# A four-layer transformer on eight cores: other priorities in the planner that orders the engines' work

### What is the reference?

```python
def block(x, c):                        # shapes (2, 512, 144), (2, 144)
    sh1, sc1, g1, sh2, sc2, g2 = split(silu(c) @ W_ada + b_ada, 6)
    h = norm(x) * (1 + sc1) + sh1
    q, k, v = heads(h @ W_qkv + b_qkv)  # 16 heads of 9; blocks 1 and 3 norm q and k
    o = softmax(q @ k.T * 9 ** -0.5) @ v
    x = x + g1 * (o @ W_proj + b_proj)
    h = norm(x) * (1 + sc2) + sh2
    mlp = gelu(h @ W1 + b1) @ W2 + b2   # block 2: the sum over experts of weight * this
    return x + g2 * mlp
```

### What does the change do?

No instruction is added or taken away from the steps; three things of the planner change, and two tables of numbers.

- `asked()`: a part that frees a bank of which none is spare has, beside its own urgency, that of the TensorE parts that wait for such a bank; it counts as urgent as the most urgent of them. The engines choose by `asked` instead of `urgent`.
- The second product of expert e (`fc2_a`) now depends on VectorE's sum of expert e - 1.
- The plan adds 0.09 us whenever TensorE changes between the kinds in `HALVES` and the others.
- `PARTS`, `LANDS` and `HEAD_START` get other numbers.

```diff
-    "mods": (("PE", 1.6), ("DVE", 0.6)), "gate": (("PE", 0.55), ("ACT", 0.3)),
-    "var": (("DVE", 0.75), ("POOL", 0.6)), "xn": (("DVE", 0.35),), "xT": (("PE", 0.3), ("ACT", 0.85)),
-    "qkv": (("PE", 0.75),), "qkv_tail": (("PE", 0.75), ("ACT", 0.9)),
-    "qkv_side": (("PE", 0.75),), "qkv_side_tail": (("PE", 0.75), ("ACT", 0.9)),
+    "mods": (("PE", 2.0), ("DVE", 0.6)), "gate": (("PE", 0.55), ("ACT", 0.3)),
+    "var": (("DVE", 0.75), ("POOL", 0.6)), "xn": (("DVE", 0.35),), "xT": (("PE", 0.27), ("ACT", 0.8)),
+    "qkv": (("PE", 0.75),), "qkv_tail": (("PE", 0.75), ("ACT", 0.7)),
+    "qkv_side": (("PE", 0.75),), "qkv_side_tail": (("PE", 0.75), ("ACT", 0.7)),
...
-    "max": (("PE", 0.23), ("DVE", 0.66)), "max_early": (("PE", 0.18), ("DVE", 0.52)),
+    "max": (("PE", 0.23), ("DVE", 0.66)), "max_early": (("PE", 0.23), ("DVE", 0.65)),
...
-    "exp": (("PE", 0.25), ("ACT", 0.57)), "pv": (("PE", 1.1),), "pv_early": (("PE", 0.85),), "pv_late": (("PE", 0.4),),
+    "exp": (("PE", 0.25), ("ACT", 0.57)), "pv": (("PE", 1.0),), "pv_early": (("PE", 0.55),), "pv_late": (("PE", 0.5),),
...
-    "oT": (("PE", 0.3), ("ACT", 0.55)), "proj": (("PE", 0.55), ("DVE", 0.65)),
-    "logits": (("PE", 0.25), ("DVE", 0.4), ("ACT", 0.25)), "route": (("DVE", 1.8),),
+    "oT": (("PE", 0.27), ("ACT", 0.45)), "proj": (("PE", 0.55), ("DVE", 0.65)),
+    "logits": (("PE", 0.5), ("DVE", 0.4), ("ACT", 0.25)), "route": (("DVE", 1.8),),
...
-LANDS = {"load": 12.0, "max_rows": 1.9, "rows_q": 2.2, "rows_k": 2.2}
+LANDS = {"load": 12.0, "max_rows": 1.3, "rows_q": 2.2, "rows_k": 2.2}
...
-    "rows_q": -15, "spread_d": 3, "spread_a": 3, "turn_k": 3, "split_q": -7, "heads_q": -15, "mods": -22, "gate": 36, "turn_early": -1,
-    "max_rows": 14, "fc1_last": 1, "fc1_a": 25, "fc1_b": 1, "inner": 1, "outer": 1, "fc2_a": 7, "fc2": 1, "add":
-    1, "xn": -2, "var": -6, "head_rstd_q": -10, "exp": -11, "pv": -17, "pv_early": -17, "pv_late": -17, "oT": 5, "proj": -9, "out_copy": -15,
-    "turn_late": -9, "max_split": 6, "qkv": -6, "qkv_tail": -6, "xT": 3, "split_k": 3,
+    "rows_q": -2, "spread_d": 3, "spread_a": 3, "turn_k": 3, "split_q": -15, "heads_q": -15, "mods": -14, "gate": 39,
+    "turn_early": -12, "max_rows": 14, "fc1_last": 1, "fc1_a": 29, "fc1_b": 10, "inner": 7, "outer": 11, "fc2_a": 12,
+    "fc2": -7, "add": 1, "var": 10, "head_rstd_q": -10, "exp": -9, "pv": -16, "pv_early": -17, "pv_late": -17, "oT": 9,
+    "proj": -11, "out_copy": -31, "turn_late": -17, "max_split": 16, "qkv": -9, "qkv_tail": 10, "max_late": 2,
+    "share": 18, "route": -8, "turn_out": 16, "logits": 4, "qkv_side_tail": 4, "xn": -1, "heads_k": -8, "qkv_side": 4,
 }
 HOP = 0.1
+SWITCH = 0.09
+HALVES = ("max", "max_early", "max_late", "max_rows", "exp", "rows_q", "rows_k", "turn_k", "spread_d", "spread_a")
...
             last_fc2 = put(("fc2", *s), (("fc2_a", *s), "PE"))
+            if e:
+                also((("fc2_a", *s), "PE"), (("fc2", l, t, e - 1), "DVE"))
...
+    frees = {name: [] for name in HELD}
+    for name, (_, kinds) in HELD.items():
+        frees[name] += [(kind, e) for kind, e in kinds.items() if e]
+    for kind, name in FREES.items():
+        frees[name].append((kind, PARTS[kind][-1][0]))
+
+    def asked(part):
+
+        banks = [name for name in HELD if not spare[name] and (part[0][0], part[1]) in frees[name]]
+        if part[0][0] in ("qkv_tail", "split_k") and part[0][0] == frees_wide(*part[0][1:3]) and not spare["WIDE"]:
+            banks.append("WIDE")
+        held_up = [urgent(p) for p in waiting["PE"] if holder.get(p[0][0]) in banks]
+        return max([urgent(part)] + held_up)
...
-                if best is None or urgent(part) > urgent(best):
+                if best is None or asked(part) > asked(best):
...
-            free_at[e] = now + length[best]
-            ending.append((now + length[best], len(order[e]), best))
+            took = length[best]
+            if e == "PE":
+                took += SWITCH * ((kind in HALVES) != halves)
+                halves = kind in HALVES
+            free_at[e] = now + took
+            ending.append((now + took, len(order[e]), best))
```

More of the change, by code:

```diff
@@ L397, in plan @@
     lines, idle = {}, {}
-    ending, now = [], 0.0
+    ending, now, halves = [], 0.0, True
     while any(waiting.values()) or ending:
```

### What did one profiled run look like?

How to read it: one execution, slowest core, us unless ns; L and a number is a source line. 1 busy time by engine, 2 the same in 40 slices (tenths; PEclk the granted TensorE clock), 3 DMA queues, 4 the chain that set the end, 5 groups by cost and what they waited for, 6 DMA issues and landing times.

```text
span 486.2 us, 11344 instructions; the slowest of 8 cores (478.1 to 486.2 us)
## 1 busy us (share of the span) xinstructions
PE 419.0 (86%) x4323; PEld 296.4 (61%) x4323; DVE 316.0 (65%) x854; ACT 252.1 (52%) x583; POOL 82.1 (17%) x102
## 2 busy tenths in 40 slices
PE   6769999999968699889987988969999997878665
PEld 3337656876746466567754744658787874736333
DVE  7684887675367668787548657885767554683531
ACT  6423767456734554557842744535667752425232
POOL 2343000005535520000101000000003600200200
PEclk8975999798998988999999997989999999997999
DMA  6122140600120600000030101000000110000000
GB/s 155 54 57 70 29 138 2 226 2 5 30 85 2 184 15 17 2 2 2 8 94 15 30 21 38 2 2 1 2 2 2 29 57 2 28 0 3 0 2 6
DMA packets 11787, 17.29 MB, mean 36 GB/s; under 512 B 2060, under 2 KB 10553, under 8 KB 11586
## 3 DMA queue, kind: packets, MB, share of 16 engines
q1 hardware_dynamic: 11735, 16.58, 11.7%
HBM read 8.64 MB, written 0.07 MB: 18 GB/s over the span
## 4 chain that ended last, share of the span: by engine, by line
PE 63%; DVE 16%; ACT 9%; issue 6%; DMA 2%; SPq 2%; POOL 1%; ACTq 0%; DVEq 0%; POOLq 0%
PE ps L903 10%; PE ps L886 8%; PE ps L828 8%; PE ps L866 8%; PE ps L829 8%; PE ps L966 6%; DVE mx L1218 6%; PE ps L810 3%; DVE hid L1335 3%; ACT probs L1045 3%; PE ps L979 2%; PE ps L982 2%; PE ps L913 1%; DMA k_rows<-k_flat 1%; DMA q_rows<-mx_moving 1%
## 5 line engine op out<-in xcount | busy, mean ns | idle before, releaser
L1218 DVE TENSOR_REDUCE mx<-ps 128x2 f32<-128x512 f32 (+3 forms) x212 | 137.2, 676 | 29.6 <-PE ps L866 27.6
L1045 ACT ACTIVATE probs<-ps 128x512 f32<-128x512 f32 x208 | 115.0, 590 | 56.0 <-PE ps L886 53.1
L866 PE MATMUL ps<-k_rows,q_rows 128*128 128x256 bf16 (+4 forms) x320 | 79.8, 329 | 11.5 <-DVE mx L1218 6.9
L886 PE MATMUL ps<-q_rows,k_rows 128*128 128x128 bf16 x832 | 76.3, 230 | 7.9 <-DMA q_rows<-mx_moving 3.7
L886 PEld LDWEIGHTS ps<-q_rows,k_rows 128*128 128x128 bf16 x832 | 58.5, 103 | 30.2 <-ACT probs L1045 11.2
L1456 POOL TENSOR_TENSOR rstd<-mv,half 128x1 f32<-128x1 f32 x29 | 16.0, 550 | 287.9 <-DVE mv L1282 235.4
L903 PE MATMUL ps<-probs,v_unit 128*32 128x128 f32 x1664 | 63.3, 283 | 1.3 <-ACT probs L1045 1.0
L1335 DVE SCALAR_TENSOR_TENSOR hid<-hid,hid_x 128x640 f32<-128x640 f32 x50 | 40.8, 821 | 22.4 <-ACT hid L1097 17.0
L810 PE MATMUL ps<-identb 128*128 128x512 bf16 x112 | 36.5, 415 | 19.1 <-DVE mx L1218 6.2
L828 PE MATMUL ps<-hT,main 128*128 128x128 f32 x250 | 50.5, 284 | 1.2 <-ACT hid L1097 0.5
L903 PEld LDWEIGHTS ps<-probs,v_unit 128*32 128x32 f32 x1664 | 42.1, 112 | 14.8 <-issue 7.0
(11 more groups left out here) (173 smaller groups left out, 521.7 us busy)
## 6 DMA issues: line engine op xcount, KB each, us to landing
q_rows<-q_flat SPq DMA_DIRECT2D x39, 108.0 KB
k_rows<-k_flat SPq DMA_DIRECT2D x30, 108.0 KB
main<-in_main SPq DMA_DIRECT2D x1, 2666.0 KB, 9.3
main<-in_main SPq DMA_DIRECT2D x3, 720.0 KB, 6.2
ada<-in_ada SPq DMA_DIRECT2D x3, 432.0 KB
main<-in_main SPq DMA_DIRECT2D x4, 216.0 KB
q_rows<-mx_moving SPq DMA_DIRECT2D x40, 4.0 KB
ada<-in_ada SPq DMA_DIRECT2D x1, 288.0 KB
```

Of the source, the lines that this page charges most:

```text
L866: last = pe.matmul(bank[:, i * width:(i + 1) * width], q_rows[0:rows, t, first_head + i], k_rows[l % 2][0:rows, kts[0]:kts[-1] + 1, first_ ...
L886: last = pe.matmul(bank[:, i * P:(i + 1) * P], k_rows[l % 2][:, kt, g * G + i], q_rows[:, t, g * G + i], start=True, stop=True)
L1045: act.activation(flat(probs[:, n % RING]), ps[:, KEYB + bank % 2], ACT.Exp).then_inc(key_read, 1)
L1218: dve.tensor_reduce(mx[:, t, part, first_head:first_head + count], scores, AX.X, ALU.max).then_inc(max_read, 1)
```

### How fast was the old version?

| What | Before |
| --- | --- |
| median time of 3 runs | 489.29 us |
| profiled execution: time, span of its slowest core | 487.94 us, 486.2 us |
| spans of the eight cores | 478.1 to 486.2 us |
| TensorE busy (PE) | 419.0 us, 86% |
| VectorE busy (DVE) | 316.0 us, 65% |
| ScalarE busy (ACT) | 252.1 us, 52% |
| GpSimd busy (POOL) | 82.1 us, 17% |
| chain that ended last: PE, DVE, ACT, issue | 63%, 16%, 9%, 6% |

### What happened to the run time?

New time over old: 0.9669, so faster.

The kernel after takes 473.16 us (median of 4 runs, 472.31 to 473.61), the one before 489.47 us beside it: ratio 0.9669, 95% interval 0.9649 to 0.9689, so 16.3 us faster. The predicted time was 484.6 us, with a range of 475 to 492.

The account below looks back on a forecast made before the run. TensorE was taken to bound the kernel, busy 419.0 of 486.2 us. From 489.3 us, 5.7 us of recovered bank waits less 1 us for new collisions, net 4.7 us, gave 484.6 us, 80% range 475 to 492 us.

Parts of the forecast that it names:

- ordering it before the next product formalises what the single bank already enforces: In the mixture of experts, VectorE's sum ordered before the next expert's product: claimed already enforced by the bank, counted as nothing.
- The 13.3 us that the sum waited for TensorE: In the mixture of experts, VectorE's sum waits 13.3 us for TensorE in six waits; no gain counted.
- The waits for score banks: TensorE's weight loads wait 22.8 us for VectorE's maxima and 11.2 us for ScalarE's exponentials to free banks.
- A sixth of 34.0 us (5.7 us): Share of TensorE's weight-load waits for maxima and exponentials taken as recovered; most of the rest called throughput within a burst.
- The dip in 400 to 450 us: TensorE busy only 40.48 of 50 us there; 6.5 us missing, placed at the turns between layers.
- called them truer: Planned durations in all layers: claimed closer to measured weightings, 0.64 and 1.08 us, moving weightings and exponentials, placing fillers better.
- The adverse case: Bank-freeing work first delays the norm, projection, keys chain opening the next layer: 492.3 us; chance of slower 0.22.
- 1 us at each turn: Loss in the adverse case at each of three turns between layers, from the delayed opening chain.
- The ceiling of about 104 us: Most a better order could recover on TensorE: 67.2 us idle plus 36.5 us of filler.
- The real work: TensorE's busy time without fillers, 382.5 us, claimed to stay whatever the order.

### Why was the prediction wrong?

**Direction right, size wrong.** The forecast was 484.6 us, 4.7 us faster than before; the kernel took 473.16 us, 16.3 us faster. The main cause is one the forecast priced at nothing: in the mixture of experts the weighted sum of an expert's output, on VectorE, had no successor in the plan and hence the lowest priority, while it held the one PSUM bank that the next expert's product needs. In the last tile it lay 9.5 us behind the last layer's maxima (product ended at 429.69 us, sum started at 439.21). With the one dependency "next product after this sum" added to the kernel before, and nothing else, the kernel took 482.18 us; with the inherited urgency alone 479.42 us; with both 480.04 us. Each brought the mixture from 168.8 to 156 or 157 us, and its last tile from 36.2 to 38.3 us, the lowest and highest of the eight cores, to 28.3 to 30.0. The change with both rules taken out and all its tables kept took 490.39 us, with 37.9 to 40.2 us in that tile. So the late sum is the cause of 7 us (the dependency alone) to 10 us (the inherited urgency, or both) of the 16.3; the rest needs the new tables as well.

**The step that failed: "ordering it before the next product formalises what the single bank already enforces, so I count nothing for it."** The bank does enforce the order at run time. It gives no priority. The planner ranks by what lies behind a part, and behind the sum it saw nothing. The 13.3 us that the sum waited for TensorE was read as the whole matter; the other side, the product waiting behind the sum, is no idle time of TensorE, which meanwhile did scores of the last layer. It shows only in the order of time. The longest of those six waits, 3.7 us, was even made by the late sum: it is the next sum, waiting for the product that had started late. The Trainium skill says in "TensorE: Matmul & The Clock Gate", Part 1, that "ACT/DVE are strict FIFO". This trace agrees: once the plan had put the maxima ahead of the sum, the sum started after them, though its input had been ready for 9.5 us.

**The waits for score banks were the wrong place for the gain.** A sixth of 34.0 us (5.7 us) was taken from the waits of TensorE's weight loads for VectorE's maxima and ScalarE's exponentials. The two rows did fall by 6.3 us, from 22.8 + 11.2 to 16.7 + 11.0, close to that sixth, but this is luck: where the plan puts fillers ahead of a score product, the first filler waits for the bank in its place, and the wait stands in the filler's row. Kernel before, then kernel after:

```profile
PEld ps L810 <- DVE mx L1218: 7.9, 7, 2.5
```

```profile
PEld ps L833 <- DVE mx L1241: 13.2, 11, 2.5
```

With these the wait for the maxima is 30.7 us before and 29.9 after, hardly less. And the inherited urgency alone, which acts on the score banks too, left the first two layers at 276.7 us against 275.3. Layers 0 and 1 gave only 2.4 of the change's 14.8 us of span.

**The dip in 400 to 450 us held more than a turn between layers.** TensorE was busy 40.48 of 50 us there, and this was put down to the opening of the next layer. The stretch also held the late sum: the tile that ends at 444.01 us took 38.3 us, against 28.7 us after the change. How much of the dip is the sum's isn't shown.

**The new durations were not what paid, and not all of them are truer.** The forecast called them truer by two weightings of the values: 0.64 us for two key tiles, where the plan held 0.85 and now 0.55, and 1.08 us for four, where it held 1.1 and now 1.0. This holds for two; for four the old number was the nearer. Without the rules, the new durations and offsets together took 490.39 us. With the rules and the new durations but the old offsets the kernel took 488.83 us, worse than with all the old tables and the rules (480.04 us). Only the new offsets on top bring 473.16. So the rules alone give 7 to 10 us of the 16.3, all the new numbers together add 5 to 7 us to them, and without the rules they give nothing. The new offsets with the old durations were not run, so whether the new durations have any part in these 5 to 7 us stays open.

**The adverse case, put at 492.3 us, did not occur in the change, but something like it did beside it.** It said that putting bank-freeing work first may delay the chain that opens the next layer. In the kernel after with the old offsets that chain was late: the last layer's third keys were copied out at 432.78 instead of 415.31 us, and that layer took 58.0 us against 46.6. The estimate of 1 us at each turn was too small for that case by a factor of ten. That bank-freeing work was what went first isn't shown: with the same rules and all the old tables the last layer took 47.7 us.

**The ceiling of about 104 us was not put to the test.** TensorE's idle plus filler time went from 103.7 to 86.2 us. The real work, which the forecast held fixed at 382.5 us, took 385.2 us, so 17.5 us recovered made 14.8 us of span. But fewer fillers are an effect: with only the fillers cut to 78, the kernel before took 493.86 us, 4.4 us more.

What stays open: which offsets or durations give the 5 to 7 us beyond the rules, and whether the change needs both of its rules. Whether moving the last tile's sum alone, with every other part in its old place, would give anything was not tried; each of these edits makes the whole plan anew.

### What carries over to other kernels?

In a planner that ranks work by what lies behind it, give every part that frees a shared buffer an edge (a dependency) to the next user of the buffer; a gate alone makes the part that opens it look worthless. To find such a fault, don't sum the waits, which a filler can take over and which leave out work done in the meantime: list where each stage closes, and in the worst stage compare when a result was ready with when its reader started. Offsets that suit one set of rules can be worth nothing under another (the old ones under the new rules and durations gave 488.83 us here against 473.16, the new ones without the rules 490.39), so change rules and tables together, and measure each corner.

### What was not expected of the hardware?

Taking away fillers that stood in TensorE's idle time made the kernel slower: 34 of them less (8.4 us less busy) cost 4.4 us, and the mean granted clock fell from 0.938 to 0.920. The Trainium skill's page "TensorE: Matmul & The Clock Gate", Part 1, says that the throttled state is the default and that activity releases it. These two kernels agree. It is not the number of fillers alone: the kernel after has 78 too, with less idle time, and its mean granted clock was 0.943.

The clock also touched the kernel after, in its last MLP, on the slowest core alone. Windows of the kernel before and then of the kernel after, with the granted clock third from the end:

```profile
474.00:478.00 4.00, 3.06 (x25) 2.62 (x26) 0.13 (x1) 1.22 (x4) 0.00 (x0) 1.00 0.00 0
```

```profile
460.00:464.00 4.00, 4.00 (x25) 3.63 (x24) 0.00 (x0) 0.96 (x4) 0.00 (x0) 0.72 0.00 0
```

The first products of that MLP run from 475.75 to 478.15 us at full clock before. After, they run from 459.96 to 463.44 us at a clock between the two levels on average, half of them at 1.2 GHz, 0.43 us for a pair instead of 0.22. On the other seven cores of that execution, and on all eight before, a pair took 0.22 us. This cost 1.1 us of the 4.4 that the last layer took back on the core that sets the time. Most of the rest is probably work that no longer ran ahead: after the mixture's last store VectorE was still busy 21.9 us, against 14.8 before.
